# Moving the ones rows, the gates and the first staging banks at the start of a gated attention kernel

**Profiler page.** One profiled execution on the slowest core, in us unless ns is written; L12 is line 12 of the kernel. 1 busy time (PEld: TensorE's weight loads), 2 busy tenths in 40 slices (PEclk: granted clock), 3 DMA queues, 4 the chain that ended last, 5 costly groups with the idle time before them and its releaser, 6 DMA issues.

```text
span 1049.0 us, 21140 instructions
## 1 busy us (share of the span) xinstructions
PE 952.6 (91%) x7706; PEld 396.1 (38%) x7706; DVE 843.5 (80%) x1438; ACT 684.4 (65%) x1420; POOL 313.7 (30%) x335
## 2 busy tenths in 40 slices
PE   3588899999999999999999999999999999989565
PEld 2223333333333434443434433444434343434333
DVE  7888988888987888787788979787888878645687
ACT  2047576777767776767667767777666766667544
POOL 3011333333321423232323324141323233334223
PEclk9999999999999999999999999999999999889889
DMA  6893342232792212123942221216832020000001
GB/s 135 124 215 93 78 118 67 67 95 62 166 125 55 81 46 60 43 64 92 127 85 58 59 72 33 69 38 137 116 61 64 11 48 27 1 11 2 11 2 41
DMA packets 157231, 74.89 MB, mean 71 GB/s; under 512 B 111096, under 2 KB 142920, under 8 KB 157128
## 3 DMA queue, kind: packets, MB, share of 16 engines
q1 hardware_dynamic: 155240, 67.70, 30.6%
q0 software_dynamic: 1760, 5.77, 2.1%
q10 hardware_dynamic: 128, 0.07, 0.0%
HBM read 43.28 MB, written 4.19 MB: 45 GB/s over the span
## 4 chain that ended last, share of the span: by engine, by line
PE 67%; DVE 18%; issue 7%; ACT 5%; POOL 2%; ACTq 0%; DVEq 0%; POOLq 0%
PE ps L963 22%; PE ps L937 14%; PE ps L880 8%; DVE mch L1193 7%; PE ps L984 6%; PE ps L1007 3%; PE ps L867 2%; PE ps L885 2%; ACT pr L692 2%; DVE ff L1100 1%; PE ps L906 1%; PE ps L943 1%; PE ps L918 1%; DVE ff L1093 1%; PE ps L908 1%
## 5 line engine op out<-in xcount | busy, mean ns | idle before, releaser
L692 ACT ACTIVATE pr<-ps 128x512 f32<-128x512 f32 (+4 forms) x832 | 398.3, 533 | 141.5 <-PE ps L937 84.3
L1193 DVE TENSOR_REDUCE mch<-ps 128x2 f32<-128x1024 f32 (+4 forms) x416 | 432.9, 1055 | 45.6 <-PE ps L885 23.4
L963 PE MATMUL ps<-pr,vf 128*33 128x512 f32 (+4 forms) x1664 | 378.3, 534 | 0.0
L937 PE MATMUL ps<-qst,kst 97*64 97x512 f16 (+4 forms) x1600 | 252.2, 371 | 12.7 <-ACT pr L692 9.2
L880 PE MATMUL ps<-kTh,qTh 32*128 32x512 f16 (+4 forms) x832 | 154.9, 370 | 21.9 <-DVE mch L1193 19.7
L880 PEld LDWEIGHTS ps<-kTh,qTh 32*128 32x128 f16 x832 | 39.6, 92 | 266.5 <-issue 115.2
L937 PEld LDWEIGHTS ps<-qst,kst 97*64 97x64 f16 (+1 forms) x1600 | 78.0, 110 | 106.3 <-ACT pr L692 67.4
L963 PEld LDWEIGHTS ps<-pr,vf 128*33 128x33 f32 (+1 forms) x1664 | 86.3, 112 | 55.1 <-issue 3.7
L1282 DVE SCALAR_TENSOR_TENSOR ff<-ps,scs,wsb 128x352 f32<-128x352 f32 x56 | 32.4, 582 | 56.0 <-PE ps L984 56.0
L984 PE MATMUL ps<-wgu,t_T 128*64 128x352 bf16 x768 | 66.5, 316 | 0.0
L486 POOL TENSOR_TENSOR ff<-ff,wsb 128x352 f32<-128x352 f32 x48 | 45.4, 946 | 67.0 <-DVE ff L1282 67.0
(11 more groups left out here) (157 smaller groups left out, 1163.4 us busy)
## 6 DMA issues: line engine op xcount, KB each, us to landing
kst<-kTh SPq DMA_DIRECT2D x128, 100.1 KB, 2.2
ksrc<-in_ctx SPq DMA_DIRECT2D x16, 768.0 KB
vf<-in_ctx SPq DMA_DIRECT2D x48, 256.0 KB, 5.6
kst<-kTl SPq DMA_DIRECT2D x64, 100.1 KB, 2.2
xs<-in_x SPq DMA_DIRECT2D x16, 256.0 KB, 4.1
qst<-qTh SPq DMA_DIRECT2D x128, 32.0 KB, 1.9
near<-in_ctx SPq DMA_DIRECT2D x4, 1024.0 KB, 7.8
out<-xs SPq DMA_DIRECT2D x16, 256.0 KB, 2.0
```

Source lines behind the costliest of these rows:

```text
L692: nc.scalar.activation(pr[0:kn, n % NP, q0:S], ps[0:kn, j, q0:S], ACT.Exp, scale=SCALE).then_inc(ex_done, 1)
L937: last = nc.tensor.matmul(ps[a:e, j, q0:S], kst[s][0:ST, r, k0 + a:k0 + e], qst[s][0:ST, r, q0:S], start=True, stop=(t < DT))
L963: nc.tensor.matmul(ps[64 * j:64 * j + VW, 2 + pp % 2, q0:S], vf[0:kn, t, h, :], pr[0:kn, n % NP, q0:S], start=(t == 0), stop=(t == NT - 1) ...
L1193: nc.vector.tensor_reduce(mch[:, qt, 2 * hp:2 * hp + 2, c], both[:, :, 0:k1 - k0], AX.X, ALU.max).then_inc(dve_free, 1)
```

**Old kernel.**

| | us |
|---|---|
| median of 3 runs (lowest, highest) | 1055.09 (1054.97, 1057.81) |
| the profiled execution, time and span | 1050.76, 1049.0 |
| TensorE busy, share of the span | 952.6, 91% |
| VectorE busy, share of the span | 843.5, 80% |
| ScalarE busy, share of the span | 684.4, 65% |
| GpSimd busy, share of the span | 313.7, 30% |
| mean granted TensorE clock, share of full | 0.978 |

**Reference program.**

```python
def _qlinear(qx, scale_x, scale, W, idx, out_idx=None):
    Wr = W[:, idx]
    w_scale = jnp.max(jnp.abs(Wr), axis=1, keepdims=True) / FP8_MAX
    qw = _fp8(Wr / w_scale)
    y = qx * scale_x @ (qw * w_scale).T * scale
    ...
# x: (4, 512, 512), ctx_2048: (4, 1601, 512), 16 heads, causal from the end of the keys
x = x + jnp.tanh(g_xattn[0]) * mha(_layernorm(x), ctx_2048, ctx_2048)
# feed-forward of width 1408, rows and weights quantised to FP8 and rounded
x = x + jnp.tanh(g_ffn[0]) * ffn(_layernorm(x))
return x
```

**Patch.** VectorE no longer writes the ones row of the second key buffer, and GpSimd no longer writes that of the first ahead of its first power: GpSimd writes both behind that power. The five parts of group 0 go to five separate PSUM places (parts 1 and 2 to the two slots, part 3 to bank 1, part 4 to bank 0, part 0 to bank 2, which first waits for VectorE's clearing of banks 2 and 3). TensorE's small product with the gate values and ScalarE's tanh of it move behind the staging of group 0, from bank 0 to bank 3, and ScalarE runs a tanh of a constant tile at its start. With three jobs fewer in the two slots, later jobs swap the slots.

```diff
+    FIRST_BANKS = {1: None, 2: None, 3: 1, 4: 0, 0: 2}
+
+    def numbered(*job, at=None, alone=None):
+        one = spare_bank(at) if at is not None and fits_one_bank(job) else alone
...
+        if alone is not None:
+            banks[job] = one
...
-        numbered("stage", 0, part)
+        numbered("stage", 0, part, alone=FIRST_BANKS[part])
...
+        warm = sb("warm", [P, QT])
...
-            nc.gpsimd.memset(kst[0][ST - 1:ST, :, :], 1.0).then_inc(ones_in[0], 1)
-            pool.wait_ge(ones_in[0], 1)
             row_std(pool, 0)
+            pool.wait_ge(rstd_ready, 1)
+            for i in range(2):
+                nc.gpsimd.memset(kst[i][ST - 1:ST, :, :], 1.0).then_inc(ones_in[i], 1)
+            for i in range(2):
+                pool.wait_ge(ones_in[i], 1)
             masked_count(pool, 0)
...
             act.wait_ge(consts, 14)
-            act.wait_ge(gate_mm, 1)
-            nc.scalar.activation(tg[:, :], ps[:, 0, 0:2], ACT.Tanh).then_inc(gate_th, 1)
+            nc.scalar.activation(warm[:, :], half[:, :], ACT.Tanh)
             stage_high(act, 0, 1)
             norm_cols(act, 0, range(QT))
             for part in PARTS[1:]:
                 stage_high(act, 0, part)
+            act.wait_ge(gate_mm, 1)
+            nc.scalar.activation(tg[:, :], ps[:, 3, 0:2], ACT.Tanh).then_inc(gate_th, 1)
...
-                if banks[job] < 4:
+                if banks[job] < 4 and job[0] != "stage":
...
             pe.wait_ge(consts, 14)
+            for part in PARTS:
+                if part == 0:
+                    pe.wait_ge(ps_clear, 1)
+                stage_turn(pe, 0, part)
             pe.wait_ge(gin, 32)
-            nc.tensor.matmul(ps[:, 0, 0:2], onesf[0:1, :], gates[0:1, :], start=True, stop=True).then_inc(gate_mm, 1)
-            for part in PARTS:
-                stage_turn(pe, 0, part)
+            nc.tensor.matmul(ps[:, 3, 0:2], onesf[0:1, :], gates[0:1, :], start=True, stop=True).then_inc(gate_mm, 1)
...
             nc.vector.memset(ps[:, 2:4, :], 0.0).then_inc(ps_clear, 1)
-            nc.vector.memset(kst[1][ST - 1:ST, :, :], 1.0).then_inc(ones_in[1], 1)
```

More of the change, by code:

```diff
@@ L143, in spare_bank @@
         return 2 + (pp + 1) % 2
-    def numbered(*job, at=None):
-        one = spare_bank(at) if at is not None and fits_one_bank(job) else None
+    FIRST_BANKS = {1: None, 2: None, 3: 1, 4: 0, 0: 2}
+    def numbered(*job, at=None, alone=None):
+        one = spare_bank(at) if at is not None and fits_one_bank(job) else alone
         if one is not None and one in last_in:
@@ L150, in numbered @@
                 one = None
-        if one is not None:
+        if alone is not None:
+            banks[job] = one
+        elif one is not None:
             last_in[one] = (at, job)
```

**After the run.** The kernel needs nearly the same time, 0.47% less.

In 16 executions the changed kernel took 1054.3 us in the median (1043.92 to 1056.08), and the kernel before, in 16 beside it, 1057.94 us (1054.89 to 1060.95). The ratio is 0.9953, with a 95% interval of 0.9938 to 0.9967: faster by 0.33 to 0.62%, which is 3.5 to 6.6 us, with 5.0 us in the middle. The two medians themselves lie 3.64 us apart (a quotient of 0.9966), close to the small end of that interval.

What follows compares the result with a forecast made beforehand. The prediction took one start-up chain, headed by VectorE's memset, to bound the first maximum; moving it from 19.42 to about 14.2 us saves 5.2, less some tenths, giving 1050.1 us, range 1046.5 to 1053.5.

Steps and rivals of the forecast that it cites:

- The memset heads the start-up chain: Before the first maximum at 19.42 us: VectorE's ones-row memset, ending at 8.78, holds back row statistics, power and shift.
- the 10.2 that the prediction allowed: At start-up without VectorE's memset: statistics begin with x at about 5.6 us, so the shift is ready by about 10.2.
- GpSimd's memsets behind the power cost nothing: On GpSimd: two memsets of 5.39 us each, about 11 us, finish before the first scores read their rows after 55 us.
- The five banks take out the waits for evictions: In group 0's staging: five banks remove TensorE's waits for evictions between the parts; no separate size given.
- The gates and the table load leave the path: At start-up: the gate values' work and ScalarE's table load no longer delay the chain; no size given.
- The keys are there at 8.3 us: Keys become the other start, landing at 8.3 us; transposes, copies and columns then bring the first maximum at about 14.2.
- Later work shifts along, with some tenths lost: Behind the first maximum: all work hangs on events and shifts by the 5.2 us gained; some tenths may be lost.
- The sum: Whole kernel: first maximum 5.2 us earlier, some tenths lost, giving 1050.1 us; faster by over 0.3% given 0.82.
- The other way, a lower clock for 9 us: Over the remaining 1,000 us: granted clock falls 1%, costing some 9 us, ending near 1059 us; slower given 0.05.

**Why the prediction came near, and where it missed.**

The main cause: the first maximum over scores, behind which the rest of the kernel follows, starts 3.9 us earlier, at 15.5 instead of 19.4 us, because the row statistics no longer wait for a memset, the parts of the first group no longer wait for each other's evictions, and the gates' product and the table load no longer stand ahead of the keys. The medians lie 3.5 to 3.6 us apart in two timings of the same kernels. When the start alone was made late again, by writing the ones rows ahead of GpSimd's power and leaving the rest of the change in place, the first maximum came at 20.45 us and the kernel took 1.0003 (0.9985 to 1.0021) of the time of before.

**The memset heads the start-up chain.** Right, but it holds only a part. With the ones rows put back where they were the first maximum came at 17.48 us; with the ones rows moved and nothing else changed it came at 18.22. Of 3.9 us the memset's move is worth 1.2 by itself, in an execution whose gate values came 0.67 us later than before, and 1.9 on top of the other parts. Without the memset the shift was ready at 9.3 us, ahead of the 10.2 that the prediction allowed, and so the keys became the start of the chain, as it said.

**GpSimd's memsets behind the power cost nothing.** Right. They ran from 9.17 to 19.97 us, and the first scores, which read the rows, began at 59.1.

**The five banks take out the waits for evictions.** Right, and worth 1.95 us: with two slots, first key transpose to first maximum took 7.64 us and not 5.69. A part of this is TensorE's clock, which the prediction left out: the four query transposes took 0.63 us, against 1.12 before. By two kernels with five banks, the one with the ones rows back where they were (0.63 us) and the one with both written ahead of the power (1.09 us), which took 4.09 and 4.29 us from ScalarE's normalised columns to the first maximum, that part is about 0.2 us, an estimate.

**The gates and the table load leave the path.** Right, but the prediction gave them no price. With both put back the first maximum came at 16.86 us, 1.3 us later, in one execution. The gate values landed at 10.1 us there, and the table load of 1.28 us came only behind their product. How the 1.3 us divide between the product and the load was not tested. The Trainium skill gives the same cost for a load: "ScalarE activation tables: per-element evaluation and per-set limits", in "What a function is on this engine", puts two functions of different sets one load of 1283 ns apart; the trace agrees, with 1.28 us for this load.

**The keys are there at 8.3 us.** This step missed. It was read from the fall of the DMA flow at 8.0 us, but the half microsecond from 8.0 to 8.5 of the kernel before still moved 100 GB/s, so that bytes flowed past 8.3 already there. In the changed kernel the flow died away between 8 and 9.5, and the chain of waits has the keys' landing end at 9.71, 1.4 us later than assumed. It explains the error at the first maximum, 14.2 predicted and 15.54 measured: from the first key transpose on, the predicted 5.9 us were 5.7.

**Later work shifts along, with some tenths lost.** Right. Between the traces of before and after, 3.88 us at the first maximum were still 3.52 at 811 us.

**The sum.** 5.0 us of gain were predicted. The first timing gave 5.0 (3.5 to 6.6), a second one of the same kernel 0.9963 (0.9938 to 0.9988), which is 3.9 us, and the start explains 3.9. So the agreement with the first timing is in part luck. The intervals do not exclude a further us of gain behind the start, but no trace shows it: what lies behind the first maximum took the same time before and after up to 811 us, within 0.4 us, and the last stretch was as long with and without the swapped slots wherever the granted clock was the same (234.5 and 234.6 us at 0.91, 231.2 and 231.2 at 0.92). The time itself, 1050.1, was reckoned from a median of 1055.09 for the kernel before; over 16 executions that kernel took 1057.94, and the changed one 1054.3, above the range that was given (1046.5 to 1053.5).

**The other way, a lower clock for 9 us.** The size was right and the cause was not the change: the same kernel, traced twice, had spans of 1042.1 and 1051.8 us, 9.1 us of which arose in one stretch of equal work at granted clocks of 0.95 and 0.88. The kernel before spread alike, from 1050.89 to 1060.41 us in 18 executions. This is also why the 6.9 us between the two first traces overstate the gain: 3.4 of them lie in the last stretch, which went with the clock.

**What to carry to other kernels.**

A start-up chain is worked through by naming for each engine what its first useful instruction waits for, and then what it would wait for next: here memset, evictions and gates each hid the others, and the value of one, alone or on top of the rest, was 1.2 to 2.0 us. When a load becomes the head of the chain, take its landing from a consumer's first start, not from where the total flow falls. A gain of 0.4% in a kernel whose single executions spread by 1% is measured where it arises, at one event that both traces have, and the traces' ends are not compared.

**What was not expected of the hardware.**

TensorE's granted clock rose within the staging. Four transposes of the queries took 1.12 us before and 0.63 in the changed kernel. There they came behind 13 key transposes without a wait (2.90 us), and the stretches around them print (stretch; length; busy time of TensorE, of its weight loads, of VectorE, ScalarE and GpSimd; granted clock; share of the DMA engines; GB/s):

```profile
13.20:16.40 3.20, 1.54 (x10) 0.86 (x10) 2.80 (x5) 3.04 (x9) 3.20 (x2) 1.00 0.72 214
16.60:56.14 39.54, 22.75 (x117) 8.26 (x117) 31.33 (x37) 3.15 (x7) 3.59 (x2) 0.50 1.02 138
```

That is 2.4 GHz for the transposes of the queries and 1.2 GHz from 16.6 us on, when TensorE waits for VectorE's maxima. With the staging put back to two slots, where waits broke the key transposes up, the same four took 1.09 us; but they took 1.09 too behind 13 unbroken ones in the run with the gates and the table put back, and why is open. The Trainium skill says in "TensorE: Matmul & The Clock Gate", "What's actually happening": "the default state is throttled, and activity releases the throttle"; the rise behind the key transposes agrees with it.

The stretch from the first maximum to the 31st reduction prints a granted clock of 0.51 after the change, and the same stretch before prints 1.00, but pairs of 512-column products took 0.60 to 0.61 us in both and the stretch 40.60 and 40.62 us. The trace of before holds no record of the clock ahead of 68 us, and such a stretch is printed as full. So the printed 1.00 at the start of the trace of before is not the clock of that stretch, and the printed means of 0.978 and 0.957 can't be set against each other.

The landing of the first keys moved from execution to execution: where nothing else held TensorE, the first key transpose began at 9.28, 9.46, 9.81, 9.85 and 10.22 us. That is 0.9 us of scatter in a start whose gain is 3.9.
